# A two-layer vision tower on one core: the first layer's experts in tiles of 256 rows with both weights stationary, and the last two routing steps of the second layer ahead of most of the last scatters

## The chip, the core and the metric

The kernel runs on one core of a Trainium2 chip. The time is device microseconds of one execution; the profile is one execution of its own. Everything is computed in fp32.

## The reference, cut to what matters

```python
# x: 64 images 3x96x96 -> 36 tokens of 192 features each (2304 tokens)
x = tokens(x)                          # shifted patches, layernorm, matmul with W
x = x + attention0(x)                  # layer 0: sparse selection, 12 heads
# layer 0, feed-forward: 8 experts, each token goes to the best 2
gate, idx = top2(softmax(xn @ router_w))
y = sum_k gate_k * (gelu(xn @ w1[e_k] + b1[e_k]) @ w2[e_k] + b2[e_k])   # 192 -> 768 -> 192
x = x + layernorm(xn + y) * gamma + beta
x = x + attention1(x)                  # layer 1: 12 heads of 64
# layer 1, feed-forward: 16 experts in 4 groups, best 2 groups, then best 4 experts
x = x + sum_k c_k * ((silu(xn @ gW[e_k]) * (xn @ gU[e_k])) @ gD[e_k]) + shared(xn)
```

## The kernel before, in words

The 2304 tokens are worked in 22 groups of 108 (three images), as 11 pairs. Layer 0 runs as a software pipeline over pairs: embedding, attention, router, and dispatch. A dispatch is an indirect DMA of GpSimd that scatters token rows into `rows_x0` in DRAM, one region per expert; each row carries its 192 features (64 of them twice), its gates and its destinations.

**First layer's experts (the first place of the change).** When all rows are scattered and the tables of tiles are computed, the stage works NT = 43 tiles of TS = 128 rows, 4608 rows in all plus at most one partly filled tile per expert. NT is fixed, so all 43 are worked, full or not. Pad rows are stored behind each expert's last row by 16 DMAs (8 early, L608; 8 after the tables, four from SP at L624 and four from ScalarE at L1118). Then for each tile t:

- SP loads its rows from `rows_x0` (L635), four buffers ahead (NX0).
- TensorE turns them (`rows_in`, L2150); VectorE copies the turned tile out of PSUM (`tile_rows0`, L1566).
- GpSimd copies the expert's w1 to a fixed place (`expert_weights0`, L828); VectorE copies b1, the half with K=64, the gate and the destination (`tile_expert0`, L1572 to L1582).
- TensorE computes the hidden layer (`hidden`): six matmuls with w1 stationary, K=128 and 128 rows moving (L2164), and six with K=64 that use the two halves of the array in turn (L2167). The results of two tiles lie in banks 1 and 2 or 3 and 4 of PSUM in turn.
- ScalarE computes six gelus (`gelu`, L1127).
- TensorE computes the output (`output`, L2176): six matmuls, the gelus' result stationary, 192 columns of w2 moving, read in place at a register's offset (`expert0` loads it). Banks 5 and 6 in turn.
- VectorE adds the bias b2 (`tile_out0`, L1589), ScalarE multiplies by the gate (`gated0`, L1134), GpSimd scatters the tile to `rows_y0` (L839).

TensorE's order is written out by hand: turns of t+2, hidden layer of t+1, output of t. GpSimd's is w1 of t+2, then the scatter of t. VectorE's is rows and expert of t+2, then the bias add of t. After the last scatter has landed (L638) SP loads the sums for the second layer (L642).

**End of the second layer's routing (the second place).** Attention of layer 1 and its routing run in steps g over the groups; GpSimd's loop (L960) holds for g: `divide1`, `spread1((g-4)/2)`, `dispatch1((g-10)/2, 1)`, `route1` and `rank_groups1((g-6)/2)` at even g, `four1((g-7)/2)`, `dispatch1((g-9)/2, 0)`, `pick1((g-7)/2)` at odd g. A `dispatch1` is four scatters of one group (L950). `four1` (L915) waits for VectorE's `keep1` (L1699), `pick1` for its `mark1`. VectorE, ScalarE and TensorE run their steps of the same numbering (`step1`, `router_step1`), among them TensorE's `ranks1` (L2348, L2349), needed by VectorE's `places1`, and that by `dispatch1` and, by order, by `keep1`. The first three pairs of the shared expert (`shared1`, L2374, `shared_out1`, L2386) are put into steps 24, 25 and 26 by the table `SHARED`; each needs a silu of ScalarE and a product of VectorE (L1820). At step 29 the counts are summed (L2394), VectorE makes the tables (`tables1`), SP and ScalarE store 16 pads (L669, L1239), and when these and the scatters have landed SP loads the first tile of the second layer's experts (L680), of which there are 87.

## Time and profile before

| | us |
|---|---|
| median of 3 runs | 1132.3 |
| lowest, highest | 1122.87, 1139.31 |
| the profiled execution, its own time | 1125.7 |
| its span, first to last instruction | 1123.9 |
| PE busy | 973.5 (87%) |
| mean granted clock of TensorE | 0.89 |

How to read the rows: times are microseconds from the span's start unless a unit stands there. PE is TensorE's matmuls, PEld its weight loads, DVE VectorE, ACT ScalarE, POOL GpSimd, SPq the DMA queue of SyncE. A timeline row is start, length, engine, line, operation, out<-in, shapes and count; the length reaches from the first start to the last end of a group, and as matmuls are pipelined with modelled ends, the time that a group takes is read between the starts of two groups. An fp32 matmul stands as two instructions, a turn as one. In brackets: idle time of the engine before the group and what ended it.

### The profile page before, as it was taken

What the parts mean: (1) busy time and instruction counts of PE and PEld (TensorE: products, weight loads), DVE (VectorE), ACT (ScalarE), POOL (GpSimd) and SP (SyncE); (2) the same over time, 40 slices, a digit from 0 to 9 for tenths busy, and PEclk for the clock granted to TensorE, in tenths of its full rate; (3) what the DMA queues carried; (4) which work ended last, traced back from release to release, by engine and by line L of the source; (5) the groups of instructions that cost most, each with busy time, mean ns of one, the idle gap of its engine ahead of it and who ended that gap; (6) DMA issues with size and microseconds to landing.
All of it is one profiled execution on the core that took longest, in us unless ns stands there. A gap on an engine that the chain in (4) does not pass through costs nothing.

```text
span 1123.9 us, 23695 instructions
## 1 busy us (share of the span) xinstructions
PE 973.5 (87%) x6899; PEld 841.7 (75%) x6899; DVE 580.2 (52%) x2101; ACT 421.0 (37%) x1518; POOL 550.4 (49%) x892
## 2 busy tenths in 40 slices
PE   7799999998479999994899999999975636999995
PEld 3788888887369999993677788887864535888884
DVE  4556656664323332223566777676542123666658
ACT  1233223322124444442356665465641102444420
POOL 0235566656623344432322467777776473666620
PEclk9989778986579999997999999899986657999998
DMA  7323222332521111112000004200120024444446
GB/s 242 90 68 119 73 70 74 101 101 104 178 78 53 53 53 53 54 44 73 31 14 14 13 27 123 93 25 30 32 71 28 28 82 135 138 139 139 130 154 195
DMA packets 52296, 93.34 MB, mean 83 GB/s; under 512 B 13058, under 2 KB 37574, under 8 KB 51467
## 3 DMA queue, kind: packets, MB, share of 16 engines
q1 hardware_dynamic: 38636, 64.28, 19.1%
q0 software_dynamic: 13152, 26.09, 7.2%
q10 hardware_dynamic: 384, 1.48, 0.5%
q8 instruction: 60, 0.98, 0.4%
q14 instruction: 64, 0.52, 0.2%
HBM read 63.96 MB, written 33.72 MB: 87 GB/s over the span
## 4 chain that ended last, share of the span: by engine, by line
PE 67%; POOL 10%; DVE 8%; issue 6%; DMA 3%; ACT 3%; SPq 3%; ACTq 1%; DVEq 0%; POOLq 0%
PE ps L2176 8%; PE ps L1947 6%; PE ps L2164 5%; PE ps L2422 5%; POOL rows_x L950 5%; PE ps L2437 4%; PE ps L2214 3%; PE ps L2167 3%; PE ps L2237 2%; PE ps L2218 2%; PE ps L2411 2%; POOL arena L957 2%; PE ps L2262 2%; PE ps L2063 2%; ACT arena L1174 2%
## 5 line engine op out<-in xcount | busy, mean ns | idle before, releaser
L996 POOL DMA_INDIRECT rows_y<-arena,dst x87 | 84.0, 966 | 64.2 <-issue 40.9
L950 POOL DMA_INDIRECT rows_x<-arena,pos x88 | 88.9, 1010 | 27.6 <-issue 22.7
L1174 ACT ACTIVATE arena<-arena,nmx 108x108 f32<-108x108 f32 x264 | 97.5, 380 | 11.0 <-DVE nmx L1739 11.0
L1127 ACT ACTIVATE arena<-ps,b1c 128x128 f32<-128x128 f32 x258 | 71.2, 375 | 80.4 <-PE ps L2167 80.4
L839 POOL DMA_INDIRECT rows_y<-arena,dst x43 | 42.3, 984 | 120.0 <-DVE dst L1582 99.2
L2176 PE MATMUL ps<-arena 128*128 x516 | 95.1, 334 | 0.0
L2176 PEld LDWEIGHTS ps<-arena 128*128 128x128 f32 x516 | 82.7, 190 | 5.1
L1947 PE MATMUL ps<-arena 126*108 126x193 f32 x352 | 81.2, 390 | 1.4 <-DVE tmp L1409 1.4
L1589 DVE TENSOR_TENSOR arena<-ps,arena 128x192 f32<-128x192 f32 x43 | 15.4, 358 | 127.7 <-PE ps L2176 127.7
L1947 PEld LDWEIGHTS ps<-arena 126*108 126x108 f32 x352 | 70.4, 212 | 6.8 <-issue 5.0
L2422 PE MATMUL ps<-arena 96*128 (+1 forms) x348 | 73.0, 332 | 0.0
L957 POOL TENSOR_TENSOR arena<-arena,rden 108x432 f32<-108x432 f32 x66 | 58.0, 905 | 30.6 <-DVE rden L1753 30.6
L2164 PE MATMUL ps<-arena 128*128 128x128 f32 x516 | 66.0, 279 | 0.9 <-DVE arena L1575 0.9
L2164 PEld LDWEIGHTS ps<-arena 128*128 128x128 f32 x516 | 62.3, 195 | 1.3 <-issue 1.3
L2422 PEld LDWEIGHTS ps<-arena 96*128 96x128 f32 (+1 forms) x348 | 56.3, 195 | 0.0
L1734 DVE TENSOR_TENSOR arena<-ps,bmask 108x1296 f32<-108x1296 f32 x22 | 33.1, 1503 | 42.6 <-PE ps L2237 42.6
L762 POOL DMA_INDIRECT rows_x<-xr,pos x44 | 45.8, 1042 | 18.3 <-issue 10.1
L1174 ACT ACTIVATION_READ_ACCUMULATOR arena<-arena,nmx 108x1 f32 x264 | 51.8, 196 | 0.0
L1867 DVE COPY arena<-ps 96x256 f32<-96x256 f32 x87 | 36.6, 420 | 28.5 <-PE ps L2411 24.2
L2437 PE MATMUL ps<-arena 97*128 x174 | 51.1, 375 | 0.1
L2262 PE MATMUL ps<-wo_t,arena 128*108 128x192 f32 x264 | 50.7, 345 | 0.0
L2411 PE MATMUL ps<-ident,arena 128*96 128x128 f32 x174 | 34.6, 281 | 17.3 <-DMA arena<-rows_x 17.3
(301 smaller groups left out, 2323.5 us busy)
## 6 DMA issues: line engine op xcount, KB each, us to landing
arena<-rows_x SPq DMA_DIRECT2D x87, 112.0 KB
arena<-in_x SPq DMA_DIRECT2D x22, 425.2 KB
arena<-rows_y SPq DMA_DIRECT2D x21, 324.0 KB
arena<-rows_x SPq DMA_DIRECT2D x43, 136.0 KB, 2.3
arena<-in_w SPq DMA_DIRECT2D x8, 576.0 KB, 6.8
arena<-in_tok_w SPq DMA_DIRECT2D x4, 945.0 KB
yl<-rows_y SPq DMA_DIRECT2D x21, 162.0 KB
arena<-in_w SPq DMA_DIRECT2D x8, 384.0 KB, 5.7
```

Of the source, the lines that this page charges most:

```text
L950: pool.indirect_dma_start(rows_x1, bass.IndirectOffsetOnAxis(pos1[j % 4][0:n, s, k:k + 1], 0), xr[g % 8][0:n, :], None).then_inc(s_scat1[j ...
L957: pool.tensor_tensor(p, p, rden[g % 2][0:R, 4 * b:4 * b + 4].unsqueeze(2).broadcast_to([R, 4, R]), ALU.mult).then_inc(s_pn1, 1)
L996: pool.indirect_dma_start(rows_y1, bass.IndirectOffsetOnAxis(dst1[t % NO][:, :], 0), yt1[t % NO][:, :], None).then_inc(s_ys[t % NO], 16)
L1127: act.activation(hT0[t % 2][:, m, :], bank[1 + 2 * (t % 2) + m % 2][:, m // 2 * TS:(m // 2 + 1) * TS], ACT.Gelu, bias=b1c[t % 2][:, m:m + ...
L1174: ex = act.activation(p1[g % 2][0:R, head_at(n), :], sm[0:R, n, :], ACT.Exp, bias=nmx[g % 2][0:R, n:n + 1], accum_out=den[g % 2][0:R, head ...
L1947: pe.matmul(bank[s][0:R, 0:D + 1], xp[g % XB][0:KP, k, :], weff[0:KP, k, :], start=(k == 0), stop=(k == KB - 1))
L2164: pe.matmul(to(m), w1s[t % 2][:, m * 128:(m + 1) * 128], xt0[t % 2][:, 0, :], start=(m < 2), stop=False)
L2176: mm = pe.matmul(bank[5 + t % 2][:, 0:D], hT0[t % 2][:, m, :], w2_t[:, :, :, :].rearrange("p e m d -> p (e m d)")[:, bass.ds(e * (FB0 * D) ...
L2262: mm = pe.matmul(bank[7][0:R, 0:D], cT[g % 2][:, m, :], wo1_t[:, m, :], start=(m == 0), stop=(m == MB1 - 1))
L2411: tr = pe.transpose(bank[t % 2][0:HW, k * TS:(k + 1) * TS], xin1[t % NX][:, k * HW:(k + 1) * HW], ident[:, :])
L2422: mm = pe.matmul(bank[2 + t % 2][:, 0:FS], xt1[t % 2][0:HW + k, k, :], wgu_t[0:HW + k, :, :, :].rearrange("p e k f -> p (e k f)") [:, bass ...
L2437: pe.matmul(bank[6 + t % 2][:, 0:D], hT1[t % 2][0:F1 + 1, :], wd_t[0:F1 + 1, :, :].rearrange("p e d -> p (e d)")[:, bass.ds(e * D, D)], st ...
```

## The change

Tiles of the first layer's experts have TB = 256 rows, loaded as two halves of 128 partitions into two buffers (NX0 = 2 in place of 4), and NT is 25. The hidden layer streams 256 columns per matmul; its six results take half banks of banks 1 and 2 and parts of 3 and 4, in one set, so that each waits for the gelus of the tile before that read the same bank. The output is computed turned: w2, copied to a fixed place by GpSimd (`output_weights0`, new), is stationary, 96 features at a time, and the gelus' 256 columns move, twelve matmuls into the one bank 5. The output bias lies with b1 per partition and is added by VectorE to the turned result; TensorE turns it back in four steps (`rows_back`, new) into bank 6, ScalarE gates the two halves out of PSUM, GpSimd scatters each. Pad blocks have 256 rows. The load of the broadcast b2 is gone, and so are TensorE's register loads.

In the second layer's routing, GpSimd's loop ends after step 23 and the rest is written out: routing of pairs 9 and 10 with one dispatch each between, then the last five dispatches. The shared expert's three pairs go to steps 26 and 27.

```diff
+TB = 2 * TS
...
-CAP1 = NTOK + TS
-NT = (N_IMG * TOK * K0 - E0) // TS + E0
+CAP1 = NTOK + TB
+NT = (N_IMG * TOK * K0 - E0) // TB + E0
...
-NX0 = 4
+NX0 = 2
...
+THR0 = -(-NTOK // TB)
+B1W = FB0 + 2
...
-        assert w_at + 3 * F0 <= A1_END
-        b1_t = sb("b1_t", [128, E0 * FB0])
+        w2_at = w_at + 3 * F0
+        assert w2_at + FB0 * D <= A1_END
+        w2s = [wqkv_t[:, :, :].rearrange("p k d -> p (k d)"), arena1[:, w2_at:w2_at + FB0 * D]]
+        b1_t = sb("b1_t", [128, E0 * B1W])
         at2_[0] = 0
...
-        xt0 = [part([2, TS]) for _ in range(2)]
-        xin0 = [part([ROW0]) for _ in range(NX0)]
+        xin0 = [part([2, ROW0]) for _ in range(NX0)]
...
-        hT0 = [part([FB0, TS]) for _ in range(2)]
-        yt0 = [part([D]) for _ in range(4)]
+        hT0 = [part([FB0, TB]) for _ in range(2)]
         assert at2_[0] <= FREE2
+        at2_[0] = FREE2 + 3 * A1 + 8 * 128 + A1 // 2
+        xt0 = [part([2, TB]) for _ in range(2)]
...
-        b2_t = arena0[:, 0:E0 * D]
-        yb0 = [arena0[:, (E0 + n) * D:(E0 + n + 1) * D] for n in range(2)]
-        b1c = slots("b1c", [128, FB0])
-        gt0 = [sb(f"gt0_{n}", [128, 1]) for n in range(4)]
-        dst0 = [sb(f"dst0_{n}", [128, 1], u32) for n in range(4)]
+        yt0 = [arena0[:, n * D:(n + 1) * D] for n in range(4)]
+        yT0 = [arena0[:, 4 * D + n * 2 * TB:4 * D + (n + 1) * 2 * TB].rearrange("p (k r) -> p k r", k=2) for n in range(2)]
+        b1c = [sb(f"b1c_{n}", [128, B1W]) for n in range(4)]
+        gt0 = [sb(f"gt0_{n}", [128, 2]) for n in range(4)]
+        dst0 = [sb(f"dst0_{n}", [128, 2], u32) for n in range(4)]
         rows_x0 = nc.dram_tensor("rows_x0", (XROWS0, ROW0), fp32).ap()
...
-        SHARED = {2 * NP + 2: (0,), 2 * NP + 3: (1,), 2 * NP + 4: (2,)}
+        SHARED = {2 * NP + 4: (0,), 2 * NP + 5: (1, 2)}
...
+        INNER = (0, 2, 1, 3, 4, 5)
+
+        def inner(m):
+
+            b, half = ((1, 0), (2, 0), (1, 1), (2, 1), (3, 0), (4, 0))[m]
+            return bank[b][:, half * TB:(half + 1) * TB]
...
-                sp.dma_start(rows_x0[1 + E0 * CAP1 + t * TS:1 + E0 * CAP1 + (t + 1) * TS, :], pad0_c[E0 + t, :, :]
+                sp.dma_start(rows_x0[1 + E0 * CAP1 + t * TB:1 + E0 * CAP1 + (t + 1) * TB, :], pad0_c[E0 + t, :, :]
...
-            sp.dma_start(b2_t[:, :], b2).then_inc(s_b2, 16)
...
-                sp.dma_start(rows_x0[bass.ds(row, TS), :], pad0_c[e, :, :]).then_inc(s_pad0, 16)
+                sp.dma_start(rows_x0[bass.ds(row, TB), :], pad0_c[e, :, :]).then_inc(s_pad0, 16)
...
-                row = sp.value_load(rowtab0[t:t + 1, 0:1], min_val=0, max_val=XROWS0 - TS)
-                sp.dma_start(xin0[t % NX0][:, :], rows_x0[bass.ds(row, TS), :]).then_inc(s_xi0[t % NX0], 16)
+                row = sp.value_load(rowtab0[t:t + 1, 0:1], min_val=0, max_val=XROWS0 - TB)
+                sp.dma_start(xin0[t % NX0], rows_x0[bass.ds(row, TB), :].rearrange("(j p) c -> p j c", j=2)
+                             ).then_inc(s_xi0[t % NX0], 16)
...
-                sp.wait_ge(s_ys0[n], 16 * ((NT - n + 3) // 4))
+                sp.wait_ge(s_ys0[n], 16 * ((2 * NT - n + 3) // 4))
...
+                return e
+
+            def output_weights0(t, e):
+                if t >= 2:
+                    pool.wait_ge(s_yp, t - 1)
+                pool.tensor_copy(w2s[t % 2], w2_t[:, :, :, :].rearrange("p e m d -> p (e m d)")[:, bass.ds(e * (FB0 * D), FB0 * D)]
+                                 ).then_inc(s_w2s, 1)
+
+            def scatter0(t):
+                pool.wait_ge(s_dst0, t + 1)
+                for j in range(2):
+                    n = 2 * t + j
+                    pool.wait_ge(s_yt0, n + 1)
+                    pool.indirect_dma_start(rows_y0, bass.IndirectOffsetOnAxis(dst0[t % 4][:, j:j + 1], 0),
+                                            yt0[n % 4], None).then_inc(s_ys0[n % 4], 16)
...
-            expert_weights0(0)
-            expert_weights0(1)
+            pool.wait_ge(s_w2, 16 * E0)
+            experts = {0: expert_weights0(0)}
+            output_weights0(0, experts[0])
+            experts[1] = expert_weights0(1)
             for t in range(NT):
                 if t + 2 < NT:
-                    expert_weights0(t + 2)
-                pool.wait_ge(s_dst0, t + 1)
-                pool.wait_ge(s_yt0, t + 1)
-                pool.indirect_dma_start(rows_y0, bass.IndirectOffsetOnAxis(dst0[t % 4][:, :], 0),
-                                        yt0[t % 4][:, :], None).then_inc(s_ys0[t % 4], 16)
+                    experts[t + 2] = expert_weights0(t + 2)
+                if t + 1 < NT:
+                    output_weights0(t + 1, experts[t + 1])
+                if t:
+                    scatter0(t - 1)
+            scatter0(NT - 1)
...
-            for g in range(2 * NP + 9):
+            for g in range(NG + 2):
...
+            spread1(NP - 1)
+            route1(NP - 2)
+            rank_groups1(NP - 2)
+            dispatch1(NP - 4, 1)
+            four1(NP - 2)
+            pick1(NP - 2)
+            route1(NP - 1)
+            rank_groups1(NP - 1)
+            dispatch1(NP - 3, 0)
+            four1(NP - 1)
+            pick1(NP - 1)
+            dispatch1(NP - 3, 1)
+            dispatch1(NP - 2, 0)
+            dispatch1(NP - 2, 1)
+            dispatch1(NP - 1, 0)
+            dispatch1(NP - 1, 1)
...
-                act.dma_start(rows_x0[bass.ds(row, TS), :], pad0_c[e, :, :]).then_inc(s_pad0, 16)
+                act.dma_start(rows_x0[bass.ds(row, TB), :], pad0_c[e, :, :]).then_inc(s_pad0, 16)
...
-                for m in range(FB0):
-                    act.activation(hT0[t % 2][:, m, :], bank[1 + 2 * (t % 2) + m % 2][:, m // 2 * TS:(m // 2 + 1) * TS], ACT.Gelu,
-                                   bias=b1c[t % 2][:, m:m + 1]).then_inc(s_hg, 1)
+                for m in INNER:
+                    act.activation(hT0[t % 2][:, m, :], inner(m), ACT.Gelu, bias=b1c[t % 4][:, m:m + 1]).then_inc(s_hg, 1)
 
             def gated0(t):
-                act.wait_ge(s_yb0, t + 1)
-                if t >= 4:
-                    act.wait_ge(s_ys0[t % 4], 16 * (t // 4))
-                act.activation(yt0[t % 4][:, :], yb0[t % 2][:, :], ACT.Copy, scale=gt0[t % 4][:, :]).then_inc(s_yt0, 1)
+                act.wait_ge(s_yq, t + 1)
+                act.wait_ge(s_gt0, t + 1)
+                for j in range(2):
+                    n = 2 * t + j
+                    if n >= 4:
+                        act.wait_ge(s_ys0[n % 4], 16 * (n // 4))
+                    act.activation(yt0[n % 4], bank[6][:, j * D:(j + 1) * D], ACT.Copy, scale=gt0[t % 4][:, j:j + 1]
+                                   ).then_inc(s_yt0, 1)
...
                 gelu(t)
-                if t >= 1:
-                    gated0(t - 1)
+                if t >= 2:
+                    gated0(t - 2)
+            gated0(NT - 2)
...
-                if t >= 2:
-                    dve.wait_ge(s_hg, FB0 * (t - 1))
-                dve.tensor_copy(b1c[t % 2][:, :], b1_t[:, bass.ds(e * FB0, FB0)]).then_inc(s_b1c, 1)
+                if t >= 4:
+                    dve.wait_ge(s_hg, FB0 * (t - 3))
+                dve.tensor_copy(b1c[t % 4][:, :], b1_t[:, bass.ds(e * B1W, B1W)]).then_inc(s_b1c, 1)
...
-                    dve.wait_ge(s_yt0, t - 3)
-                dve.tensor_copy(gt0[t % 4][:, :], xin0[t % NX0][:, bass.ds(e + DX, 1)]).then_inc(s_gt0, 1)
+                    dve.wait_ge(s_yt0, 2 * (t - 3))
+                dve.tensor_copy(gt0[t % 4][:, :], xin0[t % NX0][:, :, bass.ds(e + DX, 1)].rearrange("p j c -> p (j c)")
+                                ).then_inc(s_gt0, 1)
                 if t >= 4:
-                    dve.wait_ge(s_ys0[t % 4], 16 * (t // 4))
-                dve.tensor_copy(dst0[t % 4][:, :], xin0[t % NX0][:, bass.ds(e + (DX + E0), 1)]).then_inc(s_dst0, 1)
-                return e
...
-            def tile_out0(t, e):
+                    for j in range(2):
+                        n = 2 * (t - 4) + j
+                        dve.wait_ge(s_ys0[n % 4], 16 * (n // 4 + 1))
+                dve.tensor_copy(dst0[t % 4][:, :], xin0[t % NX0][:, :, bass.ds(e + (DX + E0), 1)].rearrange("p j c -> p (j c)")
+                                ).then_inc(s_dst0, 1)
+
+            def tile_out0(t):
+                dve.wait_ge(s_yp, t + 1)
+                dve.wait_ge(s_b1c, t + 1)
                 if t >= 2:
-                    dve.wait_ge(s_yt0, t - 1)
-                dve.wait_ge(s_yp, t + 1)
-                dve.tensor_tensor(yb0[t % 2][:, :], bank[5 + t % 2][:, 0:D], b2_t[:, bass.ds(e * D, D)], ALU.add).then_inc(s_yb0, 1)
+                    dve.wait_ge(s_yq, t - 1)
+                dve.tensor_tensor(yT0[t % 2][0:HW, :, :], bank[5][0:HW, 0:2 * TB].rearrange("p (k r) -> p k r", k=2),
+                                  b1c[t % 4][0:HW, FB0:B1W].unsqueeze(2).broadcast_to([HW, 2, TB]), ALU.add).then_inc(s_yb0, 1)
...
-            def expert0(t):
-                return pe.value_load(etab0[t:t + 1, 0:1], min_val=0, max_val=E0 - 1)
...
-                    tr = pe.transpose(bank[(0, 7)[t % 2]][:, k * TS:(k + 1) * TS], xin0[t % NX0][:, k * KA:(k + 1) * KA], ident[:, :])
+                    for j in range(2):
+                        tr = pe.transpose(bank[(0, 7)[t % 2]][:, k * TB + j * TS:k * TB + (j + 1) * TS],
+                                          xin0[t % NX0][:, j, k * KA:(k + 1) * KA], ident[:, :])
...
-                if t >= 2:
-                    pe.wait_ge(s_hg, FB0 * (t - 1))
-
-                def to(m):
-                    return bank[1 + 2 * (t % 2) + m % 2][:, m // 2 * TS:(m // 2 + 1) * TS]
-
                 for m in range(FB0):
-                    pe.matmul(to(m), w1s[t % 2][:, m * 128:(m + 1) * 128], xt0[t % 2][:, 0, :], start=(m < 2), stop=False)
+                    if t:
+                        pe.wait_ge(s_hg, FB0 * (t - 1) + (2, 4, 2, 4, 5, 6)[m])
+                    pe.matmul(inner(m), w1s[t % 2][:, m * 128:(m + 1) * 128], xt0[t % 2][:, 0, :], start=(m not in (2, 3)),
+                              stop=False)
                 for m in range(FB0):
                     of = slice(m % 2 * KH, (m % 2 + 1) * KH)
-                    mm = pe.matmul(to(m), w1hs[t % 2][of, m // 2 * 128:(m // 2 + 1) * 128], xt0[t % 2][of, 1, :],
-                                   start=False, stop=(m >= FB0 - 2))
+                    mm = pe.matmul(inner(m), w1hs[t % 2][of, m // 2 * 128:(m // 2 + 1) * 128], xt0[t % 2][of, 1, :],
+                                   start=False, stop=(m >= 2))
...
-            def output(t, e):
-                if t >= 2:
-                    pe.wait_ge(s_yb0, t - 1)
-                for m in range(FB0):
-                    pe.wait_ge(s_hg, FB0 * t + m + 1)
-                    mm = pe.matmul(bank[5 + t % 2][:, 0:D], hT0[t % 2][:, m, :],
-                                   w2_t[:, :, :, :].rearrange("p e m d -> p (e m d)")[:, bass.ds(e * (FB0 * D) + m * D, D)],
-                                   start=(m == 0), stop=(m == FB0 - 1))
+            def output(t):
+                pe.wait_ge(s_w2s, t + 1)
+                if t:
+                    pe.wait_ge(s_yb0, t)
+                for n, m in enumerate(INNER):
+                    pe.wait_ge(s_hg, FB0 * t + n + 1)
+                    for k in range(2):
+                        mm = pe.matmul(bank[5][0:HW, k * TB:(k + 1) * TB], w2s[t % 2][:, m * D + k * HW:m * D + (k + 1) * HW],
+                                       hT0[t % 2][:, m, :], start=(n == 0 and k == 0), stop=(n == FB0 - 1 and k == 1))
...
-            experts = {0: expert0(0), 1: expert0(1)}
+            def rows_back(t):
+                pe.wait_ge(s_yb0, t + 1)
+                if t:
+                    pe.wait_ge(s_yt0, 2 * t)
+                for j in range(2):
+                    for k in range(2):
+                        tr = pe.transpose(bank[6][:, j * D + k * HW:j * D + (k + 1) * HW], yT0[t % 2][0:HW, k, j * TS:(j + 1) * TS],
+                                          ident[0:HW, 0:HW])
+                tr.then_inc(s_yq, 1)
...
             rows_in(0)
             rows_in(1)
             hidden(0)
@@ -2187,9 +2246,10 @@
                     rows_in(t + 2)
                 if t + 1 < NT:
                     hidden(t + 1)
-                if t + 2 < NT:
-                    experts[t + 2] = expert0(t + 2)
-                output(t, experts[t])
+                if t:
+                    rows_back(t - 1)
+                output(t)
+            rows_back(NT - 1)
```

## Rows read from the trace of the kernel before

**Rows 1.** The page's chain that ended last, share of the span by engine and by line.

```profile
PE 67%; POOL 10%; DVE 8%; issue 6%; DMA 3%; ACT 3%; SPq 3%; ACTq 1%; DVEq 0%; POOLq 0%
PE ps L2176 8%; PE ps L1947 6%; PE ps L2164 5%; PE ps L2422 5%; POOL rows_x L950 5%; PE ps L2437 4%; PE ps L2214 3%; PE ps L2167 3%; PE ps L2237 2%; PE ps L2218 2%; PE ps L2411 2%; POOL arena L957 2%; PE ps L2262 2%; PE ps L2063 2%; ACT arena L1174 2%
```

**Rows 2.** Busy time (instructions) of PE, PEld, DVE, ACT, POOL; clock, DMA share, GB/s.

```profile
400.00:440.00 40.00, 40.00 (x338) 37.63 (x336) 12.26 (x54) 17.89 (x60) 15.21 (x18) 1.00 0.19 53
```

**Rows 3.** Timeline of one tile of the first layer's experts: start, us, instructions.

```profile
398.77 2.22 PE L2176 MATMUL ps<-arena 128*128 x12
...
399.23 0.83 POOL L828 COPY arena<-arena 128x768 f32 x1
...
400.83 0.38 PE L2150 MATMUL ps<-ident,arena 128*128 128x128 f32 x2
...
401.05 1.50 PE L2164 MATMUL ps<-arena 128*128 128x128 f32 x12
401.21 0.36 DVE L1589 TENSOR_TENSOR arena<-ps,arena 128x192 f32<-128x192 f32 x1 [3.03 <-PE ps L2176]
...
402.48 0.94 PE L2167 MATMUL ps<-arena 64*128 64x128 f32 x12
...
403.35 2.22 PE L2176 MATMUL ps<-arena 128*128 x12
```

**Rows 4.** Timeline of PE elsewhere at the full clock: 216, 192 and 384 columns.

```profile
81.28 1.63 PE L2000 MATMUL ps<-xT,wqkv_t 96*96 96x216 f32 x8
82.75 1.47 PE L2011 MATMUL ps<-wqkv_t,xT 96*108 96x192 f32 x8
84.05 0.53 PE L2024 MATMUL ps<-ident,xr 108*96 108x108 f32 x4
...
605.75 1.45 PE L2225 MATMUL ps<-arena,xT 128*108 128x384 f32 x4
607.13 0.90 PE L2229 MATMUL ps<-arena,xT 64*108 64x384 f32 x4
607.96 1.33 PE L2253 MATMUL ps<-arena 108*64 108x108 f32 x24
```

**Rows 5.** Timeline of the start and the end of the first layer's expert stage.

```profile
305.02 4.84 SPq L624 DMA_DIRECT2D rows_x<-in_pad_c  x4
...
309.34 0.90 POOL L762 DMA_INDIRECT rows_x<-xr,pos  x1 [0.30 <-issue]
...
313.96 30.46 SPq L635 DMA_DIRECT2D arena<-rows_x  x11
...
512.91 4.17 PE L2176 MATMUL ps<-arena 128*128 x24
...
521.39 1.58 SPq L642 DMA_DIRECT2D yl<-rows_y  x4
```

**Rows 6.** Busy time by stretch before the stage's first load, columns as in rows 2.

```profile
308.00:310.00 2.00, 0.00 (x0) 0.00 (x0) 0.00 (x0) 0.00 (x0) 1.56 (x2) 0.50 0.80 239
...
312.00:314.00 2.00, 0.00 (x0) 0.00 (x0) 0.00 (x0) 0.00 (x0) 0.00 (x0) 0.50 0.03 10
```

**Rows 7.** Timeline of POOL at the end of the second layer's routing.

```profile
869.54 0.23 POOL L879 TENSOR_SCALAR arena<-arena 108x2 f32<-108x2 f32 x1 [0.44 <-DVE arena L1667]
...
888.83 0.19 POOL L915 COPY arena<-arena 108x8 f32<-108x8 f32 x1 [9.60 <-DVE arena L1699]
...
906.80 0.19 POOL L915 COPY arena<-arena 108x8 f32<-108x8 f32 x1 [0.97 <-DVE arena L1699]
...
929.86 0.90 POOL L950 DMA_INDIRECT rows_x<-arena,pos  x1 [0.30 <-issue]
```

**Rows 8.** Timeline of PE and of SP's queue over the same stretch.

```profile
880.29 5.96 PE L2374 MATMUL ps<-arena 96*96 96x216 f32 x16
...
921.11 9.61 SPq L669 DMA_DIRECT2D rows_x<-in_pad_c  x8
...
934.26 25.93 SPq L680 DMA_DIRECT2D arena<-rows_x  x21
```

More of the change, by code:

```diff
@@ L64, in vit_tower @@
               wqkv, bqkv, sel_w, sel_b, temp, wo, bo,
-              rt_w, rt_b, w1, w1h, b1, w2, b2, gam, bet,
+              rt_w, rt_b, w1, w1h, b1, w2, gam, bet,
               wqkv1, wqkh1, wvh1, wo1,
@@ L263, in vit_tower @@
         assert at2_[0] <= scratch_at + 2 * F0
-        b2_t = arena0[:, 0:E0 * D]
-        yb0 = [arena0[:, (E0 + n) * D:(E0 + n + 1) * D] for n in range(2)]
-        b1c = slots("b1c", [128, FB0])
-        gt0 = [sb(f"gt0_{n}", [128, 1]) for n in range(4)]
-        dst0 = [sb(f"dst0_{n}", [128, 1], u32) for n in range(4)]
+        yt0 = [arena0[:, n * D:(n + 1) * D] for n in range(4)]
[3 more added lines that the diff above has]
+        dst0 = [sb(f"dst0_{n}", [128, 2], u32) for n in range(4)]
         rows_x0 = nc.dram_tensor("rows_x0", (XROWS0, ROW0), fp32).ap()
-        rows_y0 = nc.dram_tensor("rows_y0", (NTOK * K0 + 2 * E0 * TS, D), fp32).ap()
-        assert 2 * E0 * CAP1 > (E0 * CAP1 + E0 * TS) and 16 * E0 >= NT
+        rows_y0 = nc.dram_tensor("rows_y0", (NTOK * K0 + 2 * E0 * TB, D), fp32).ap()
+        assert 2 * E0 * CAP1 > (E0 * CAP1 + E0 * TB) and 16 * E0 >= NT
         yl0 = [sb(f"yl0_{n}", [128, K0 * D]) for n in range(4)]
@@ L391, in vit_tower @@
         s_w2 = sem("s_w2")
-        s_b2 = sem("s_b2")
+        s_w2s = sem("s_w2s")
+        s_yq = sem("s_yq")
         s_x = [sem(f"s_x_{b}") for b in range(XB)]
@@ L1547, in _ @@
             dve.tensor_tensor_scan(upto0, onesr[:, 0:E0], tiles0, 0.0, ALU.mult, ALU.add).then_inc(s_tab0, 1)
-            dve.tensor_scalar(delta0, tiles0, -float(TS), float(CAP1), ALU.mult, ALU.add).then_inc(s_tab0, 1)
+            dve.tensor_scalar(delta0, tiles0, -float(TB), float(CAP1), ALU.mult, ALU.add).then_inc(s_tab0, 1)
             dve.wait_ge(s_tab0, 6)
@@ L1555, in _ @@
             dve.tensor_scalar(etab0[:, :], ef0, float(E0 - 1), None, ALU.min).then_inc(s_tab0, 1)
-            dve.scalar_tensor_tensor(rf2_0, tile_t[:, :], float(TS), rf0, ALU.mult, ALU.add).then_inc(s_tab0, 1)
+            dve.scalar_tensor_tensor(rf2_0, tile_t[:, :], float(TB), rf0, ALU.mult, ALU.add).then_inc(s_tab0, 1)
             dve.wait_ge(s_tab0, 10)
@@ L1599, in _ @@
                     tile_rows0(t + 2)
-                    experts[t + 2] = tile_expert0(t + 2)
-                tile_out0(t, experts[t])
+                    tile_expert0(t + 2)
+                tile_out0(t)
             dve.wait_ge(s_w4, 5 * 16)
@@ L2134, in _ @@
             pe.matmul(bank[4][:, 0:E0], ones[0:R, :], total0[NG % 3][0:R, :], start=True, stop=True).then_inc(s_cnt0, 1)
-            for k, w in enumerate((s_w1, s_w2)):
-                pe.wait_ge(w, 16 * (E0 + 2 * (1 - k)))
             pe.wait_ge(s_rv0, rv0(NP - 1, "key"))
             pe.wait_ge(s_tab0, TAB0)
-            def expert0(t):
-                return pe.value_load(etab0[t:t + 1, 0:1], min_val=0, max_val=E0 - 1)
             def rows_in(t):
@@ L2563 @@
     wqkh1 = wqkh1.reshape(2 * KH, 8 * 128)
+    b12 = np.zeros((128, E0, B1W), np.float32)
+    b12[:, :, 0:FB0] = a["L0_ffn_b1"].reshape(E0, FB0, 128).transpose(2, 0, 1)
+    b12[0:HW, :, FB0:] = a["L0_ffn_b2"].reshape(E0, 2, HW).transpose(2, 0, 1)
     arrays = dict(
```

23 lines of the change are left out of this document (11 added, 12 removed).

## The prediction

> **What bounds the kernel now.** I read the chain of waits on the page first: two thirds of it is TensorE's own work, and the three matmul lines of the first layer's experts, L2176, L2164 and L2167, are among its largest [rows 1]. Then the busy time by stretch in the middle of that stage: of 40 us TensorE is busy all 40, at the full granted clock (2.4 GHz), while VectorE has 12.3, ScalarE 17.9 and GpSimd 15.2 [rows 2]. Then the timeline of one tile. The output of one tile starts at 398.77 and that of the next at 403.35, so a tile of 128 rows costs 4.58 us, and the four TensorE groups stand back to back: output 2.06, two turns of rows 0.22, K=128 half of the hidden layer 1.43, K=64 half 0.87 [rows 3]. 43 tiles make 196.9 us. So the stage is bound by how long TensorE needs for a row, and nothing that another engine gives up counts here. The second place of the change is bound otherwise: between 869 and 931 GpSimd issues the last routing steps and scatters of the second layer, with a hole of 9.60 us in it, and the first tile of the second layer's experts is loaded at 934.26, 3.5 us after the last scatter has been issued [rows 7, 8].
>
> **Part 1: tiles of 256 rows.** *Count of tiles.* (4608-8)//256+8 = 25 in place of (4608-8)//128+8 = 43. All are worked, full or not, so 6400 rows pass in place of 5504, 16% more.
>
> *Price of an instruction.* An fp32 matmul is two instructions (six hidden matmuls stand as x12). With columns streamed on the moving side: 128 columns 0.22/2 = 0.110 us (turns), 192 columns 1.30/8 = 0.163, 216 columns 1.47/8 = 0.184 [rows 3, 4]. The steps are 0.83 to 0.88 ns a column over an offset of about 4 ns: the price follows the columns and there is nothing of a fixed weight load left in it for 256 columns to share out. At 384 columns, four instructions and four that run in pairs take 2.21 us, six steps of 0.32 with some 0.3 for two changes of row group, on the same line [rows 4]. So 256 columns cost 0.184+40x0.00083 = 0.217. Bounds: 0.205, if 0.4 us of those 2.21 were overhead (0.30 a step at 384 columns, 0.74 ns a column from 128 on), and 0.230, the group average of the output (2.06/12 = 0.172) continued with 0.9 ns a column.
>
> *A tile.* Group overheads from rows 3: 0.11 in the K=128 half (1.43-12x0.110), 0.21 in the K=64 half, whose twelve go in six steps of two (0.87-6x0.110), 0.09 in the output (2.06-12x0.164). New: K=128 half 12x0.217+0.11 = 2.71; K=64 half 6x0.217+0.21 = 1.51; four turns of rows in 4x0.110 = 0.44. The output is now turned: weights stationary, 96 of 192 features at a time, 256 rows moving, so 6x2 matmuls or 24 instructions: 24x0.217+0.09 = 5.30, where two old tiles needed 4.12. Four turns back, new, 0.44 (no more than 128 columns each). Sum 10.40 us against 9.16 for two old tiles. The hidden half gains 0.38, the output loses 1.18, the turns back 0.44. 25x10.40 = 260.0 against 196.9: **+63.1 us**. The bounds of the price (42 steps a tile) give -0.50 and +0.55 a tile, or +50 and +77.
>
> *What lies beside it and stays hidden.* At twice the rows, the others need per tile at most twice their old share of 4.58 us [rows 2]: ScalarE 4.1, VectorE 2.8, GpSimd 3.5. GpSimd adds a copy of 1152 columns of output weights, 1.25 at the rate of the 768-column copy (0.83), so 4.7; VectorE's bias add has 512 columns in place of 192 and grows to about 1, so 3.3 [rows 3]. All are under half of 10.4. The new waits on single buffers: the hidden layer of t+1 waits for the gelus of t, which run during output(t-1), 5.3 us long, and need at most ScalarE's 4.1 with the gatings; output(t) waits for the bias add of t-1, which has turn-in and hidden(t+1), 4.7 us, to finish; rows_back(t-1) the same. Two tile buffers in place of four: the load of t+2 is issued when t has been turned and its gates copied, a period and a half ahead, and lands in some 2 to 3 us. Queued behind these waits are only steps of the same tile. Without that cover each microsecond of wait costs 25. Gone are TensorE's register loads and the expert-offset weights on the moving side: worth nothing, since the groups stand back to back.
>
> *Ends of the stage.* Before the first tile, pad blocks double (16 of 256 rows). The old eight late ones are issued from 305.02 on and moved at 239 GB/s, the scatters among them, with the last at 309.34 and the first load at 313.96 [rows 5, 6]. 1.1 MB more at that rate is 4.6 us; a fall of the rate to almost nothing after 312 leaves part of it free [rows 6]. I take +2.5 (0 to +5). The dropped output bias (0.8 MB) was loaded earlier and out of the way: 0. The first two hidden layers follow each other with no output between, so the second waits for gelus once, and the last output waits for a bias add once: +2 (0 to 4). After the last output come the bias add, turns, two gatings and two scatters in place of one each; old 516.97 to 521.39, 4.4 us: +2 (0 to 4) [rows 5].
>
> **Part 2: order of the last routing.** The GpSimd work is the same, only its order differs: route1(10) and its ranking move ahead of dispatch1(8,0), which used to come two dispatches before them, and the shared expert's steps move from loop steps 24, 25 and 26 to 26 and 27. Its first matmuls (5.96 us on TensorE from 880.29, then ScalarE and VectorE) so no longer stand between ranks1(8) and keep1(9) [rows 8]. It was for those that GpSimd idled 9.60 us before L915 at 888.83; 0.97 was lost before L915 at 906.80 [rows 7]. In the new order dispatch1(7,1), 5.2 us, covers keep1(9), and dispatch1(8,0), 5.8 us, covers keep1(10), which now waits for the shared expert: TensorE reaches it at about 883, ends at 889.4, and keep1(10) is ready about 2.6 us later, at 892, just when that dispatch ends. Lost: marking is no longer covered by a dispatch, 0.4 twice. So the last scatter moves from 929.86 to about 921, by 9 to 10 us. What comes after: the tables need ranks1(10), now behind all three shared steps on TensorE (at 5.96 us or less each, about 906), then the last shared output, and SP's eight pad stores, 9.61 us, would start at about 912 in place of 921.11 and end at 922 [rows 8]. Scatter and pads thus end together as before: **-9 us** (0 to -12).
>
> **The sum.** 1125.7 (span 1123.9 and 1.8 around it) +63.1+2.5+2+2-9 = 1186.3. The median shown, 1132.3, is 6.6 above the profiled execution, and the three runs spread over 16 us; I put half of it on top: **1189 us**. Clear of noise is about 2%, 23 us.
>
> **A rule against this.** Rows 3 and 4 show TensorE at the full clock with the price per instruction proportional to moving columns. The Trainium skill (TensorE: Matmul & The Clock Gate, Back-to-back issue gap) says that in a stream of load and matmul pairs both set the spacing, some 81 ns at 128 columns but only 131 at 512; by that slope wide tiles would win, as in the first rival. The trace does not agree: 0.110 at 128 columns, 0.184 already at 216.
>
> **Rivals.** *Weight loads set the price (the other side, faster or level).* If an instruction's 0.110 at 128 columns were all a load of 128 stationary columns, 256 would cost the same: 42x0.110+0.41+0.88 = 5.91 a tile, 148 for 25, -49; with ends and part 2: 1125.7-49+6.5-9 = 1074. If half were load, 0.165: 42x0.165+1.29 = 8.2, 205, +8.6, and 1132, no change. It decides from 0.158 a step downward. For it: every pair has its load on the weight side, nearly as busy as the matmuls. Against: the price at 192, 216 and 384 columns lies on a line through zero. Chance 4%, half of it faster.
> *A new wait in each tile.* Single PSUM buffers close a ring, hidden, gelu, output, bias add, turns back, and TensorE stalls 1 us a tile: +25, 1214. Against: each link has 4.7 to 5.3 us of cover and needs at most 4.1. Chance 7%.
> *Part 2 gives nothing*, since the tables end behind the shared steps: 1198. The hole is real, but so is the queue on TensorE, whose clock there is low. Chance 9%.
> The forecast's own case has 80%, its own range 1174 to 1203. The range 1171 to 1206 takes in the third rival and leaves the first and most of the second out. Faster by over 2%: 0.02, within 2%: 0.02, slower: 0.96.
>
> **What would show it.** Right: a tile period of 10.4 us, TensorE busy throughout at the full clock; output group 5.3, hidden groups 2.7 and 1.5, the group of 24 at 0.217 an instruction; no hole over 1 us on GpSimd between 870 and the last scatter (shifted by the stage), and the first expert load 9 us closer to the last attention step. Wrong: a period under 9.2 (columns don't set the price), or idle time before hidden or output by ScalarE or VectorE in each tile (a ring), or GpSimd waiting before four1(10) for over 2 us.

## The result, and the profile after

| | us |
|---|---|
| after, median of 4 runs | 1189.13 (1183.18 to 1196.28) |
| before, median beside them | 1133.87 |
| ratio after to before | 1.0503, 95% interval 1.0402 to 1.0604 |
| the profiled execution of after, its own time / span | 1183.18 / 1181.3 |

The kernel is 5% slower. Forecast: 1189, range 1171 to 1206. Between the two profiled executions lie 57.5 us (forecast 60.6), and the profile says where. Here and below a ratio compares fast executions alone, while the medians are over all executions, so a ratio need not be the quotient of the medians beside it.

The profile's chain of work that ended last, by engine and by line. The three matmul lines of the expert stage held 16% of the span before [rows 1]; the output line L2227 and the hidden ones L2212 and L2216 now hold 20%, of a longer span.

```profile
PE 68%; POOL 12%; DVE 8%; issue 5%; DMA 3%; ACT 2%; SPq 2%; POOLq 0%; DVEq 0%; ACTq 0%
PE ps L2227 11%; PE ps L2212 6%; PE ps L2002 6%; POOL rows_x L982 5%; PE ps L2482 5%; PE ps L2497 4%; PE ps L2274 3%; PE ps L2216 3%; POOL arena L989 2%; PE ps L2297 2%; PE ps L2278 2%; PE ps L2118 2%; PE ps L2434 2%; PE ps L2471 2%; PE ps L2322 2%
```

Busy time in the middle of the stage, columns as in [rows 2]: TensorE is still busy all 40 us at the full clock; weight loads fell from 37.6 to 31.0, ScalarE from 17.9 to 11.7, and neither shortens the stage, which TensorE bounds.

```profile
400.00:440.00 40.00, 40.00 (x222) 31.01 (x221) 8.94 (x24) 11.69 (x32) 14.82 (x16) 1.00 0.17 49
```

Timeline of one tile of 256 rows, to hold against [rows 3]:

```profile
441.77 0.60 PE L2201 MATMUL ps<-ident,arena 128*128 128x128 f32 x4
...
441.97 0.69 DVE L1644 TENSOR_TENSOR arena<-ps,b1c 96x512 f32<-96x512 f32 x1 [7.72 <-PE ps L2227]
442.21 2.75 PE L2212 MATMUL ps<-arena 128*128 128x256 f32 x12
...
442.73 1.15 POOL L848 COPY wqkv_t<-arena 128x1152 f32 x1
...
444.89 1.57 PE L2216 MATMUL ps<-arena 64*128 64x256 f32 x12
446.39 0.55 PE L2237 MATMUL ps<-ident,arena 96*128 96x96 f32 x4
446.51 2.30 ACT L1175 ACTIVATE arena<-ps,b1c 128x256 f32<-128x256 f32 x6 [7.26 <-PE ps L2216]
446.78 5.35 PE L2227 MATMUL ps<-arena 128*96 128x256 f32 x24
...
451.96 0.60 PE L2201 MATMUL ps<-ident,arena 128*128 128x128 f32 x4
```

From start to start the groups take 0.44, 2.68, 1.50, 0.39 and 5.18 us: 10.19 a tile, with no bracket on a TensorE row. 25 make 254.8 against 196.9.

The ends of the stage, as in [rows 5]. The pads are issued at 305.31 and the first load follows 11.30 us later (before 8.94). The last output starts at 575.09; its bias add, turns (after 0.78 us of waiting), gatings and scatters follow one another until the loads of the sums at 586.64.

```profile
305.31 4.47 SPq L637 DMA_DIRECT2D rows_x<-in_pad_c  x4
...
316.61 8.40 SPq L648 DMA_DIRECT2D arena<-rows_x  x4
...
575.09 5.35 PE L2227 MATMUL ps<-arena,wqkv_t 128*96 128x256 f32 x24
...
580.48 0.69 DVE L1644 TENSOR_TENSOR arena<-ps,b1c 96x512 f32<-96x512 f32 x1 [5.82 <-PE ps L2227]
581.22 0.55 PE L2237 MATMUL ps<-ident,arena 96*128 96x96 f32 x4 [0.78 <-DVE arena L1644]
...
586.64 1.58 SPq L656 DMA_DIRECT2D yl<-rows_y  x4
```

The end of the second layer's routing, GpSimd with SP's queue and TensorE, as in [rows 7, 8]. The two holes of 9.60 and 0.97 us are gone; the last scatter is issued 50.3 us after the first row shown in place of 60.3.

```profile
939.22 0.23 POOL L911 TENSOR_SCALAR arena<-arena 108x2 f32<-108x2 f32 x1 [0.44 <-DVE arena L1722]
...
961.18 0.19 POOL L947 COPY arena<-arena 108x8 f32<-108x8 f32 x1 [0.16 <-DVE arena L1754]
...
989.49 0.90 POOL L982 DMA_INDIRECT rows_x<-arena,pos  x1 [0.31 <-issue]
973.07 9.71 SPq L683 DMA_DIRECT2D rows_x<-in_pad_c  x8
992.49 7.02 SPq L694 DMA_DIRECT2D arena<-rows_x  x7
```

Cut at the same events, the difference of the two spans is:

| stretch | before | after | difference |
|---|---|---|---|
| start to the issue of the late pads | 305.02 | 305.31 | +0.3 |
| late pads to first load of a tile | 8.94 | 11.30 | +2.4 |
| first load of a tile to first load of sums | 207.43 | 270.03 | +62.6 |
| to the last pair's spread, attention 1 (869.54, 939.22) | 348.15 | 352.58 | +4.4 |
| to the first load of the second layer's experts | 64.72 | 53.27 | -11.4 |
| to the end | 189.6 | 188.8 | -0.8 |

### The profile page after: what moved, and what is told of

The parts are those of the page before. It is cut to its first block, busy times and chain, and to the rows that moved or that the text cites. A ratio compares the mean times of both kernels' runs of the same rounds, so it can differ in the third digit from the quotient of the medians.

```text
span 1181.3 us, 22173 instructions
## 1 busy us (share of the span) xinstructions
PE 1030.8 (87%) x6665; PEld 852.1 (72%) x6665; DVE 578.0 (49%) x1993; ACT 401.6 (34%) x1415; POOL 569.6 (48%) x906
## 4 chain that ended last, share of the span: by engine, by line
PE 68%; POOL 12%; DVE 8%; issue 5%; DMA 3%; ACT 2%; SPq 2%; POOLq 0%; DVEq 0%; ACTq 0%
PE ps L2227 11%; PE ps L2212 6%; PE ps L2002 6%; POOL rows_x L982 5%; PE ps L2482 5%; PE ps L2497 4%; PE ps L2274 3%; PE ps L2216 3%; POOL arena L989 2%; PE ps L2297 2%; PE ps L2278 2%; PE ps L2118 2%; PE ps L2434 2%; PE ps L2471 2%; PE ps L2322 2%
## 5 line engine op out<-in xcount | busy, mean ns | idle before, releaser
L1175 ACT ACTIVATE arena<-ps,b1c 128x256 f32<-128x256 f32 x150 | 57.5, 482 | 197.6 <-PE ps L2216 197.6
L856 POOL DMA_INDIRECT rows_y<-arena,dst x50 | 48.9, 978 | 153.3 <-ACT arena L1184 145.7
L1044 POOL DMA_INDIRECT rows_y<-arena,dst x87 | 84.5, 972 | 61.1 <-issue 42.6
L1644 DVE TENSOR_TENSOR arena<-ps,b1c 96x512 f32<-96x512 f32 x25 | 17.2, 687 | 196.2 <-PE ps L2227 196.2
L2212 PE MATMUL ps<-arena 128*128 128x256 f32 x300 | 71.4, 389 | 0.8 <-POOL arena L842 0.5
L2227 PE MATMUL ps<-arena,wqkv_t 128*96 128x256 f32 x312 | 69.6, 379 | 0.0
L2227 PE MATMUL ps<-arena 128*96 128x256 f32 x288 | 64.1, 379 | 0.0
L2212 PEld LDWEIGHTS ps<-arena 128*128 128x128 f32 x300 | 56.6, 195 | 8.9 <-issue 1.4
L2227 PEld LDWEIGHTS ps<-arena,wqkv_t 128*96 128x96 f32 x312 | 49.8, 163 | 15.5 <-issue 0.3
L2227 PEld LDWEIGHTS ps<-arena 128*96 128x96 f32 x288 | 46.0, 163 | 14.0
```

The source lines that it names most:

```text
L856: pool.indirect_dma_start(rows_y0, bass.IndirectOffsetOnAxis(dst0[t % 4][:, j:j + 1], 0), yt0[n % 4], None).then_inc(s_ys0[n % 4], 16)
L1044: pool.indirect_dma_start(rows_y1, bass.IndirectOffsetOnAxis(dst1[t % NO][:, :], 0), yt1[t % NO][:, :], None).then_inc(s_ys[t % NO], 16)
L1175: act.activation(hT0[t % 2][:, m, :], inner(m), ACT.Gelu, bias=b1c[t % 4][:, m:m + 1]).then_inc(s_hg, 1)
L2212: pe.matmul(inner(m), w1s[t % 2][:, m * 128:(m + 1) * 128], xt0[t % 2][:, 0, :], start=(m not in (2, 3)), stop=False)
L2227: mm = pe.matmul(bank[5][0:HW, k * TB:(k + 1) * TB], w2s[t % 2][:, m * D + k * HW:m * D + (k + 1) * HW], hT0[t % 2][:, m, :], start=(n == ...
```

## The experiments

The theory: the tiles cost 58 us because TensorE's time follows the columns that it streams, 32 of it for more rows and the rest for the turned output; the routing gives about 10 back. The rivals: weight loads or the number of instructions set the price; waits in a ring; the routing gives nothing.

**e1, the second part alone** (before with GpSimd's new order and `SHARED` of the change), and **e2, the first part alone**:

```diff
-        SHARED = {2 * NP + 4: (0,), 2 * NP + 5: (1, 2)}
+        SHARED = {2 * NP + 2: (0,), 2 * NP + 3: (1,), 2 * NP + 4: (2,)}
...
-            for g in range(NG + 2):
+            for g in range(2 * NP + 9):
...
-            spread1(NP - 1)
-            route1(NP - 2)
...
-            dispatch1(NP - 1, 1)
```

> The kernel before with the second part of the change alone. My theory: the hole of 9.60 us on GpSimd goes and the first tile of the second layer's experts is loaded 9 to 10 us closer to the last attention step, so the median falls by about 9 us (ratio 0.991 to 0.993), tiles of the first layer at 4.58 us as before. Rival (part 2 gives nothing, the profile after shows a nearer load only because of something else): ratio 1.00. Rival (the shared steps, now late, delay the counts): ratio above 1.

> The kernel after with the old order of the last routing, so the first part alone. My theory: parts add up; about 9 to 10 us above the kernel after, near 1197 us, ratio to before about 1.058, of which 58 us are tiles (25 of 10.19 against 43 of 4.58) and the rest the two ends of the stage. If part 2 gives nothing the ratio stays at 1.050.

Measured: e1 1120.88 against 1130.75, ratio 0.9952 (0.9913 to 0.9992); the forecast range of 0.991 to 0.993 lies at the lower end of the interval, and the rival's 1.00 just outside it. In its profile the stretch from the last pair's spread to the first expert load is 53.50 us, as in the kernel after, and what follows is not longer (188.7). e2: 1191.9, ratio 1.0533 (1.0472 to 1.0593); its expert stage takes 270.00 us and the routing stretch 63.75, where the kernel after has 270.03 and 53.27 and the kernel before 207.43 and 64.72. So the parts add up in the profiles, and the second is worth about 11 us there. The medians do not show it: e2 lies 2.8 us above the kernel after, where 9 to 10 were expected, and the executions of the two overlap.

**e3, tiles of 256 rows with the output as before.** The matmuls are shown; with them the copy of w2 and the turns back are left out, and VectorE adds the broadcast b2 to each half of 128 rows again.

```diff
-                        mm = pe.matmul(bank[5][0:HW, k * TB:(k + 1) * TB], w2s[t % 2][:, m * D + k * HW:m * D + (k + 1) * HW],
-                                       hT0[t % 2][:, m, :], start=(n == 0 and k == 0), stop=(n == FB0 - 1 and k == 1))
+                        mm = pe.matmul(bank[5 + j][:, 0:D], hT0[t % 2][:, m, j * TS:(j + 1) * TS],
+                                       w2_t[:, :, :, :].rearrange("p e m d -> p (e m d)")[:, bass.ds(e * (FB0 * D) + m * D, D)],
+                                       start=(n == 0), stop=(n == FB0 - 1))
```

> The kernel after, with tiles of 256 rows for loads, turns and the hidden layer, but the output as before: the gelus' result stationary in two halves of 128 rows, 192 columns of w2 moving, no turning back. 24 instructions either way. My theory (the price follows the moving columns): output 24x0.163+0.1 or two old groups, 4.1 us in place of 5.2, and 0.4 us of turns less: a tile of 8.7 us, 25 make 218, so about 36 us below the kernel after, near 1150, ratio 1.01 to 1.02 to before. Rival (the number of instructions or weight loads sets the price): only the turns go, 9.8 us a tile, 10 us below the kernel after, near 1178.

Measured: 1143.43, ratio 1.0126 (1.0054 to 1.0198). Its timeline of TensorE:

```profile
400.40 4.17 PE L2222 MATMUL ps<-arena 128*128 x24
404.40 0.60 PE L2197 MATMUL ps<-ident,arena 128*128 128x128 f32 x4
404.84 2.75 PE L2208 MATMUL ps<-arena 128*128 128x256 f32 x12
407.52 1.57 PE L2212 MATMUL ps<-arena 64*128 64x256 f32 x12
409.02 4.17 PE L2222 MATMUL ps<-arena 128*128 x24
```

The same 24 instructions take 4.00 us with 192 columns where they took 5.18 with 256. The tile is 8.62 us, the stage 230.8, 39 less than after. The rival (10 less) falls. And 8.62 for 256 rows is 6% less than two old tiles, 9.16: most of that, 0.42, is the hidden layer (2.68+1.50 against twice 1.43+0.87), so wide tiles do pay a little there.

**e4, 50 tiles of 128 rows,** with the counts of early pads raised to match:

```diff
-NT = (N_IMG * TOK * K0 - E0) // TS + E0
+NT = (N_IMG * TOK * K0 - E0) // TS + E0 + 7
...
-            for t in range(E0):
+            for t in range(E0 + 7):
```

> The kernel before with 50 tiles of 128 rows in place of 43, so that it works the same 6400 rows as the kernel after (seven more blocks of pad rows are stored early). My theory: the extra rows cost 7x4.58 = 32 us, ratio 1.028, so over half of the 58 us that the tiles of 256 rows cost is rows and 26 are the dearer tile. Rival (empty tiles are cheap, because their cost is hidden beside something): less than 10 us.

Measured: 1157.2, ratio 1.0248 (1.0189 to 1.0308), with the forecast 1.028 inside. The stage takes 239.49 us, 32.1 more than before, 7x4.58 to a tenth. Padding costs full price.

**e5, half of the columns in the output**, from the second tile on (the other half is left out):

```diff
-                        mm = pe.matmul(bank[5][0:HW, k * TB:(k + 1) * TB], w2s[t % 2][:, m * D + k * HW:m * D + (k + 1) * HW],
-                                       hT0[t % 2][:, m, :], start=(n == 0 and k == 0), stop=(n == FB0 - 1 and k == 1))
+                        w = TS if t else TB
+                        mm = pe.matmul(bank[5][0:HW, k * TB:k * TB + w], w2s[t % 2][:, m * D + k * HW:m * D + (k + 1) * HW],
+                                       hT0[t % 2][:, m, 0:w], start=(n == 0 and k == 0), stop=(n == FB0 - 1 and k == 1))
```

> The kernel after, but from the second tile on the output's matmuls move only the first 128 of the 256 columns, so the second half of each tile's output is left out (stale values are scattered in its place). The same number of matmuls and weight loads. My theory (columns set the price): the 24 instructions of the output fall from 0.216 to 0.110 us, a tile from 10.19 to about 7.6 us, the kernel by some 61 us to about 1122. Rival (a load of the stationary weights sets the price): no change of the tile, 10.2 us. Between them, if both count as two equal parts: 8.9 us a tile.

Measured: 1126.24, ratio to before 0.9953 (0.9901 to 1.0004), 63 under the kernel after. Its TensorE:

```profile
402.63 2.79 PE L2228 MATMUL ps<-arena 128*96 128x128 f32 x24
405.26 0.60 PE L2201 MATMUL ps<-ident,arena 128*128 128x128 f32 x4
...
410.26 2.79 PE L2228 MATMUL ps<-arena,wqkv_t 128*96 128x128 f32 x24
```

The group takes 2.63 us, 0.110 an instruction against 0.216, and the tile 7.63. Every weight load was kept and the price fell to half, so the loads did not set the 0.216. By the rule of the Trainium skill (TensorE: Matmul & The Clock Gate, Back-to-back issue gap), 81 ns at 128 columns and 131 at 512, a straight line between the two gives, as an estimate, 17 ns an instruction for the 128 columns taken away; they were worth 106 here.

**e6, the turns back issued twice:**

```diff
                     for k in range(2):
-                        tr = pe.transpose(bank[6][:, j * D + k * HW:j * D + (k + 1) * HW], yT0[t % 2][0:HW, k, j * TS:(j + 1) * TS],
+                        for _ in range(2):
+                            tr = pe.transpose(bank[6][:, j * D + k * HW:j * D + (k + 1) * HW], yT0[t % 2][0:HW, k, j * TS:(j + 1) * TS],
```

> The kernel after with each of the four turns back issued twice. My theory (TensorE is busy throughout, no other engine is near the bound): 0.4 us more a tile, 10.6 us, 10 to 11 us in all, ratio to after 1.009. Rival (a ring of waits sets the period, TensorE's busy time being modelled): no change of the period.

```profile
402.12 0.88 PE L2238 MATMUL ps<-ident,arena 96*128 96x96 f32 x8
402.84 5.34 PE L2227 MATMUL ps<-arena 128*96 128x256 f32 x24
...
412.64 0.88 PE L2238 MATMUL ps<-ident,arena 96*128 96x96 f32 x8
```

The period, from 402.12 to 412.64, is 10.52 us, 0.33 more: four turns of 96 columns at 0.083. The stage grew by 8.3 us to 278.3, so each added instruction is paid and no ring of waits had slack to give. These turns have 128 stationary columns, as the turns of rows have, whose 128 moving columns take 0.110: at the same weight load the price again follows the moving columns. The expectation (10.6) had priced them at 128 columns. The time, 1182.87, ratio 1.0488 (1.0422 to 1.0554), is too coarse for it.

**e7, GpSimd's order alone** (the loop and the steps behind it as in the change, `SHARED` as before), and **e8, the shared expert's steps alone** (`SHARED` as in the change, GpSimd's loop as before), each on the kernel before.

> The kernel before with GpSimd's new order of the last routing alone, the shared expert's pairs left in steps 24, 25 and 26. My theory: the hole came from the first shared pair standing on TensorE, ScalarE and VectorE ahead of the ninth pair's routing. With it still there GpSimd waits again, but has one dispatch to put into the wait: 0 to 5 us better than before (ratio 0.996 to 1.000). Rival (the order of GpSimd alone does it): ratio 0.992.

> The kernel before with the shared expert's three pairs in steps 26 and 27 alone, GpSimd's order as before. My theory: most of the 9.60 us hole goes, since nothing of the shared expert stands ahead of keep1(9), but keep1(10) now waits for the shared pair with no dispatch over it: 3 to 8 us better than before (ratio 0.993 to 0.997). Rival (GpSimd's order alone does it): ratio 1.000.

Ratios 0.9978 (0.9940 to 1.0017) and 0.9980 (0.9944 to 1.0016): the times part them neither from each other nor from the kernel before. The stretch from the last pair's spread to the first expert load does: 64.7 us before, 61.8 in e7, 58.3 in e8, 53.5 with both (e1). GpSimd's waits in e7, then in e8:

```profile
886.56 0.19 POOL L915 COPY arena<-arena 108x8 f32<-108x8 f32 x1 [4.44 <-DVE arena L1715]
...
894.06 0.31 POOL L886 TENSOR_SCALAR arena<-arena 108x32 f32<-108x32 f32 x1 [4.25 <-ACT arena L1213]
```

```profile
887.82 0.19 POOL L915 COPY arena<-arena 108x8 f32<-108x8 f32 x1 [2.73 <-DVE arena L1699]
...
905.66 0.19 POOL L915 COPY arena<-arena 108x8 f32<-108x8 f32 x1 [0.82 <-DVE arena L1699]
```

With the order alone, a dispatch covers half of the hole, but the next pair's router result now comes late behind the shared pair. With the steps alone, 2.73 and 0.82 remain uncovered. Alone they give 3.0 and 6.4, together 11.2: each change removes a wait that limits the other.

**e9, one dispatch more moved,** on e1; **e10, e1 again,** beside it; **e11, pad blocks of 256 rows** on the kernel before (`rows_x0[bass.ds(row, TB), :]` and the like in the two queues, tiles as before). The edit of e9, in step 22:

```diff
-                    if 0 <= g - 10 < NG:
+                    if 0 <= g - 10 < NG and g < NG:
                         dispatch1((g - 10) // 2, 1)
                     if 0 <= g - 6 < NG:
                         route1((g - 6) // 2)
                         rank_groups1((g - 6) // 2)
+                    if g == NG:
+                        dispatch1((g - 10) // 2, 1)
```

> The kernel of e1 (before, with the second part of the change) with one dispatch more moved: dispatch1(6,1) in step 22 goes behind route1(8) and rank_groups1(8), so that it covers the 4.68 us that GpSimd waits for keep1(8) ahead of L915 in e1. The router's result for pair 8 is there 9 us before route1(8) starts. My theory: that wait goes, the last scatter and the first load of the second layer's experts come 4 to 5 us nearer to the step before, the kernel lies 4 us under e1 and about 15 us under before (ratio 0.986 to 0.990). Rival: GpSimd is not what sets the time there, spread1(10) waits for the attention instead, and the stretch from L915 to the load only gets a new wait: same time as e1.

> The kernel of e1 a second time, for a narrower interval beside e9: its profile shows the stretch from spread1(10) to the first expert load 11 us shorter than before, its median only 5 us less, interval 1 to 10. Theory: nothing gives it back and the executions scatter; pooled, the ratio comes to 0.990 to 0.993. Rival: 5 us are given back somewhere; ratio 0.995 again, and a stage behind the load is longer in the profile.

> The kernel before with pad blocks of 256 rows in place of 128, tiles as before. Theory (the start of the stage waits for the pads to land): the first load of the first layer's experts comes 2.4 us later after the late pads' issue, 11.3 in place of 8.9 us. Rival (the later first load of the kernel after comes from its load in two halves or its buffers): 8.9 us as before.

e10: 1118.01, ratio 0.9895 (0.9857 to 0.9932); with e1's 0.9952, weighted by their intervals, 0.992, within 0.990 to 0.993. Over all executions the medians lie 9.9 us (e1) and 14.2 us (e10) under the kernel before, on both sides of the 11.2 of the stretch. No stage behind the load is longer, so nothing is given back. e9: 1114.99 against 1132.18, ratio 0.9824 (0.9758 to 0.9891), more than the 0.986 to 0.990 expected, though the interval reaches into it; it has the lowest median of all kernels here. The wait in e1, then the same step and the load in e9:

```profile
858.47 0.19 POOL L915 COPY arena<-arena 108x8 f32<-108x8 f32 x1 [4.68 <-DVE arena L1715]
```

```profile
847.88 0.23 POOL L879 TENSOR_SCALAR arena<-arena 108x2 f32<-108x2 f32 x1
...
857.96 0.20 POOL L915 COPY arena<-arena 108x8 f32<-108x8 f32 x1
...
920.97 127.91 SPq L680 DMA_DIRECT2D arena<-rows_x  x87
```

From pair 9's spread (847.88) to the load it is 73.1 us in e9, 78.0 in e10 and 78.1 in e1: 4.9 less, as expected. The rival (a new wait in its place) falls. Against e10's median e9 is 3.0 less, and that difference alone is within the scatter of the runs.

e11 ran once, 1133.96. Its pads and first load:

```profile
305.06 5.18 SPq L625 DMA_DIRECT2D rows_x<-in_pad_c  x4
...
316.84 2.58 SPq L636 DMA_DIRECT2D arena<-rows_x  x3
```

11.78 us in place of 8.94, with the old loads and buffers: the pads are what delays the stage. One profile is enough here, as the other runs scatter little: 8.5 to 9.0 us with pad blocks of 128 rows, 11.3 to 11.7 with 256. The stage after it is unchanged, 207.8.

## Why the prediction came true, term by term

- *Price by the column: right, forecast 0.217, measured 0.216* (5.18/24); the hidden halves 2.68 and 1.50 against 2.71 and 1.51. e3, e5 and e6 show that it is columns and neither loads nor the number of instructions.
- *The tile: 10.40 forecast, 10.19 measured,* so 57.9 us in place of 63.1, inside the bounds of 50 to 77. The excess is an overhead of 0.09 carried over to the output, and turns back priced at 128 columns (0.44) where they move 96 (0.39; e6: 0.083 each). Of the 57.9, seven old tiles' worth, 32.1, is padding (e4), and 25.8 is the dearer tile. e3 splits those: with the old output a tile costs 8.62, so the turned output with its turns back costs 39.3 over 25 tiles (10.19-8.62 each), and the wide tile otherwise gives 13.5 back (9.16-8.62 each). Even then 25 tiles take 215.5, more than the 196.9 of the 43 old ones, because of the padding.
- *Nothing else comes to the surface: right.* The gelus start 0.12 us after the K=64 half has ended and have the 5.18 us of the output for 2.30 of work plus 0.77 of gatings; the copy of output weights takes 1.15 (forecast 1.25), the bias add 0.69 (forecast about 1). No TensorE row of the tile has a bracket. The new wait in each tile, +25, did not come.
- *Ends: right.* Late pads +2.4 (forecast +2.5), caused by the pads (e11). First load to sums less the tiles: 270.0-254.8 = 15.3 against 207.4-196.9 = 10.5, +4.8 (forecast +4).
- *Part 2: right in place, too small: -9 forecast, -11.4 measured.* The last scatter moved by 10.05, as worked out. The step that missed is the pads. The prediction has them start at about 912 and end with the scatters "as before". Before, they did: the last packets of the scatters ended at 932.8 and those of the pads at 933.0, and SP's queue waited 0.3 us for the pads at the end (L673 is the wait ahead of the first load):

```profile
SPq L673 <- DMA rows_x<-arena,pos: 2.3, 1, 2.3
SPq L673 <- DMA rows_x<-in_pad_c: 0.3, 1, 0.3
```

In the kernel after, the pads are issued 33.9 us after the last pair's spread, not 42.5 (912 less 869.54), and have landed at 985.5, while the last scatter lands at 991.3. That gives 1.4 us beside the 10.05: the 0.3 for which the pads were waited, and 1.1 because the last scatter, with nothing beside it, lands 1.8 us after its issue and not 2.9. The other profiles have the same two cases: load 4.4 to 4.9 us after the last scatter's issue where pads and scatters end together (before, e2, e4, e8, e11), 3.0 where the pads end earlier (the rest). The pads came early by 8.6 us against the prediction, the larger part of it because the second and third shared pair took 3.17 and 3.10 us on TensorE where the upper end, 5.96 each, had been reckoned. The gain does not hang on that: in e1 the second pair took 6.07, the pads were issued 36.9 us after the spread, and the stretch is 53.5 all the same. The two stretches of the kernel after, under the first pair and under the third with what surrounds it; the granted clock is the third number from the end:

```profile
952.50:958.50 6.00, 6.00 (x18) 4.46 (x17) 0.56 (x2) 0.00 (x0) 4.25 (x12) 0.51 0.05 16
...
962.00:970.00 8.00, 7.72 (x50) 7.17 (x49) 3.15 (x11) 1.05 (x2) 6.17 (x13) 1.00 0.12 39
```

- *The sum was helped by what it did not hold, which is luck.* The terms measure 57.9+4.8+2.4-11.4 = 53.7 where 60.6 was forecast. The profiles differ by 57.5, mainly because attention 1, which the change does not touch, took 352.6 us against 348.2. So the forecast for the profiled execution was 3.1 us too high (1186.3 against 1183.18), and the 3.3 us put on top for the median were 2.6 too few (the median is 5.95 above the profiled execution): two misses that cancel, and 1189 stands beside 1189.13.
- *Attention 1 goes with the granted clock, which the prediction has no term for.* The stretch, which is the same code in all but e9, against the mean granted clock over it: 348.1 to 349.3 us at 0.92 or 0.93 (before, e1, e3, e4, e5, e6), 352.3 and 352.6 us at 0.91 (e10, after), 353.5 to 353.9 us at 0.90 (e2, e7, e8, e11). In before and after:

```profile
521.39:869.54 348.15, 304.97 (x2516) 251.66 (x2516) 216.91 (x617) 174.52 (x713) 195.62 (x372) 0.92 0.15 45
```

```profile
586.64:939.22 352.58, 308.44 (x2516) 254.85 (x2516) 216.04 (x617) 173.42 (x712) 196.22 (x371) 0.91 0.15 45
```

So the longer stretches are those in which TensorE stood longer at the lower of its two levels, 1.2 in place of 2.4 GHz. That the clock is the cause is read from this agreement and not tested, and what decides in one execution how long the lower level lasts was not found.
